# Sparse and local attention heads: narrower compressed scores, the local mask on VectorE, and the norms of query and key applied later

## The diff under test

The compressed part is cut at the last position that the tile can see, (t + 1) x 32 columns, in scores, maximum, replacement, exponentials, selection and scaling. The mask product shrinks to the last 32 compressed columns; the local mask is added by VectorE in the instruction that takes the maximum. The rotation no longer multiplies by the norms: the query's norm becomes the scale of the exponentials (and of the negated maximum), and GpSimd multiplies the rotated key by its own. Rotation is done in the step of the eviction, as one product for query and key together. The clamp and doubling of the sums stays only in tile 0, without the doubling; the factor 0.5 goes into the eviction of the context. The reciprocal comes after the wait for the next scores.

```diff
         def end_col(t):
-            return SPARSE + P * (((t + 1) * P // RATIO + P - 1) // P)
+            return SPARSE + (t + 1) * P // RATIO
...
 # TensorE
-                        nc.tensor.matmul(ps[:, bank, lo:hi], identb[:], mask[:, t, lo:hi], start=True, stop=False)
...
-                        nc.tensor.matmul(ps[:, bank, SPARSE:hi], q, ckT[:, 0:hi - SPARSE], start=False,
+                        nc.tensor.matmul(ps[:, bank, SPARSE:hi], q, ckT[:, 0:hi - SPARSE], start=True, stop=False)
+                        nc.tensor.matmul(ps[:, bank, hi - P // RATIO:hi], identb[:], ends[:], start=False,
                                          stop=True).then_inc(scores_done, 1)
...
 # VectorE
+            nc.vector.memset(probs[:], 0.0).then_inc(cleared, 1)
...
-                    m = n - 1
+                    m = n
-                        dve.wait_ge(rstd_ready, i)
-                        for j in range(2):
-                            r = rs[:, m % 2, j:j + 1]
-                            row = qkv[:, m % V_RING, j * DA:(j + 1) * DA]
-                            nc.vector.scalar_tensor_tensor(turn[:, m % 2, j, :], row, r, straight[:, j, m % T, :],
-                                                           ALU.mult, ALU.mult)
-                            ins = nc.vector.scalar_tensor_tensor(
-                                cross[:, m % 2, j, :].rearrange("p (b c) -> p b c", b=2),
-                                row[:, 0:ROT_A].rearrange("p (b c) -> p b c", b=2)[:, ::-1, :], r,
-                                crossed[:, j, m % T, :].rearrange("p (b c) -> p b c", b=2), ALU.mult, ALU.mult)
-                        ins.then_inc(rope_ready, 1)
+                        if m >= 2 or not first:
+                            dve.wait_ge(flipped, i - 1)
+                        dve.wait_ge(qkv_ready, i + 1)
+                        row = qkv[:, m % V_RING, 0:2 * DA].rearrange("p (j c) -> p j c", j=2)
+                        nc.vector.tensor_tensor(turn[:, m % 2], row, straight[:, :, m % T, :], ALU.mult)
+                        nc.vector.tensor_tensor(
+                            cross[:, m % 2].rearrange("p j (b c) -> p j b c", b=2),
+                            row[:, :, 0:ROT_A].rearrange("p j (b c) -> p j b c", b=2)[:, :, ::-1, :],
+                            crossed[:, :, m % T, :].rearrange("p j (b c) -> p j b c", b=2), ALU.mult).then_inc(rope_ready, 1)
...
-                        nc.vector.tensor_scalar(sums[:, m % 2, :], sums[:, m % 2, :], 1e-9, 2.0, ALU.max, ALU.mult).then_inc(sums_ready, 1)
-                        dve.wait_ge(sums_ready, i - 3)
+                        if t == 0:
+                            nc.vector.tensor_scalar(sums[:, m % 2, :], sums[:, m % 2, :], 1e-9, 1.0, ALU.max, ALU.mult).then_inc(sums_ready, 1)
+                            dve.wait_ge(sums_ready, pair * 2 + m // T + 1)
+                        if live(n - 3, first, last):
+                            dve.wait_ge(scores_done, i - 2)
                         nc.vector.reciprocal(recip[:, m % 2, :], sums[:, m % 2, :]).then_inc(recip_ready, 1)
...
-                        nc.vector.tensor_reduce(negmax[:, m % 2, 0:1], ps[:, bank, lo:SPARSE], AX.X, ALU.max, negate=True)
-                        nc.vector.max(tops[:, m % 2, :], ps[:, bank, SPARSE:hi]).then_inc(tops_ready, 1)
+                        nc.vector.tensor_tensor_reduce(masked[:, m % 2, lo:SPARSE], ps[:, bank, lo:SPARSE], near[:, lo:SPARSE], 1.0,
+                                                       MASKED, ALU.add, ALU.max, tops[:, m % 2, 0:1])
+                        nc.vector.max(tops[:, m % 2, 1:9], ps[:, bank, SPARSE:hi]).then_inc(tops_ready, 1)
                         dve.wait_ge(tops_ready, i - 2)
-                        nc.vector.tensor_scalar(negmax[:, m % 2, 1:2], tops[:, m % 2, 0:1], -1.0, -MASKED * 1e-10,
-                                                ALU.mult, ALU.min)
+                        dve.wait_ge(rstd_ready, i - 2)
+                        nc.vector.tensor_scalar(negmax[:, m % 2, :], tops[:, m % 2, 0:2], rs[:, t, 0:1], -1.0,
+                                                ALU.mult, ALU.mult).then_inc(negated, 1)
+                        # tile 0 alone: the clamp of negmax in a second instruction
...
 # GpSimd, after the addition of the cross part and the two steps that make rs
+                        nc.gpsimd.tensor_tensor(turn[:, n % 2, 1, :], turn[:, n % 2, 1, :], rs[:, n % T, 1:2].to_broadcast([P, DA]),
+                                                ALU.mult).then_inc(turn_ready, 1)
...
 # ScalarE
-                        nc.scalar.activation(probs[:, m % 2, lo:SPARSE], ps[:, bank, lo:SPARSE], ACT.Exp,
-                                             bias=negmax[:, m % 2, 0:1], accum_out=sums[:, m % 2, 0:1])
+                        nc.scalar.activation(probs[:, m % 2, lo:SPARSE], masked[:, m % 2, lo:SPARSE], ACT.Exp,
+                                             bias=negmax[:, m % 2, 0:1], scale=rs[:, t, 0:1], accum_out=sums[:, m % 2, 0:1])
                         nc.scalar.activation(expo[:, m % 2, 0:hi - SPARSE], ps[:, bank, SPARSE:hi], ACT.Exp,
-                                             bias=negmax[:, m % 2, 1:2]).then_inc(exp_ready, 1)
+                                             bias=negmax[:, m % 2, 1:2], scale=rs[:, t, 0:1]).then_inc(exp_ready, 1)
```

More of the change, by code:

```diff
@@ L246, in sb @@
             return ctx.enter_context(nc.sbuf_tensor("a_" + name, shape, dt))
-        mask = sb("mask", [P, T, BANK], BF16)
+        masked = sb("masked", [P, 2, 2 * P])
         wcmp, wcmp_wide, bcmp = sb("wcmp", [P, K]), sb("wcmpw", [P, K, P]), sb("bcmp", [P, 1])
@@ L261, in sparse_and_local @@
         bias = sb("bias", [P, 2, 3 * DA])
+        near, ends = sb("near", [P, 2 * P]), sb("ends", [P, P // RATIO], BF16)
         consts_in, wcmp_in, wkv_in, mask_in, wo_in = (sem("a_" + n) for n in ("consts", "wcmp", "wkv", "mask", "wo"))
@@ L309, in _ @@
                 sp.dma_start(a["bias"][:, s], d["bqkv"][s:s + 1, :].to_broadcast([P, 3 * DA])).then_inc(w_in[s], 16)
-            sp.dma_start(a["mask"][:], d["mask_a"]).then_inc(mask_in, 16)
+            sp.dma_start(a["near"][:], d["near_a"]).then_inc(mask_in, 16)
+            sp.dma_start(a["ends"][:], d["ends_a"]).then_inc(mask_in, 16)
             sp.dma_start(a["wo"][:], d["wo"]).then_inc(wo_in, 16)
@@ L424, in heads @@
 def heads(nc, sem, d, a):
-    x, xp, spare, ps, ident, identb, mask, straight, crossed, ckT, ckv, wo, bo, half_power, eps, wo_in, mask_in, tables_ready = (
-        a[n] for n in ("x", "xp", "spare", "ps", "ident", "identb", "mask", "straight", "crossed", "ckT", "ckv", "wo", "bo",
+    x, xp, spare, ps, ident, identb, masked, near, ends, straight, crossed, ckT, ckv, wo, bo, half_power, eps, wo_in, mask_in, tables_ready = (
+        a[n] for n in ("x", "xp", "spare", "ps", "ident", "identb", "masked", "near", "ends", "straight", "crossed", "ckT", "ckv", "wo", "bo",
                        "half_power", "eps", "wo_in", "mask_in", "tables_ready"))
@@ L436, in heads @@
         sem("h_" + n) for n in ("flip", "flipr", "scor", "tops", "stat", "exp", "pick", "sums", "rec"))
-    scaled, probs_flipped, probsT_ready, ctx_done, ctx_ready, ms_ready = (
-        sem("h_" + n) for n in ("scal", "pflip", "pT", "ctxd", "ctxr", "ms"))
+    scaled, probs_flipped, probsT_ready, ctx_done, ctx_ready, ms_ready, negated, added, cleared = (
+        sem("h_" + n) for n in ("scal", "pflip", "pT", "ctxd", "ctxr", "ms", "neg", "add", "clear"))
     w, wp, bias, w_in, high_ready, split_ready = (a[n] for n in ("w", "wp", "bias", "w_in", "high_ready", "split_ready"))
@@ L446, in heads @@
         qkv = sb("qkv", [P, V_RING, 3 * DA])
-        ssq, ms, rs = sb("ssq", [P, 2, 2]), sb("ms", [P, 2, 2]), sb("rs", [P, 2, 2])
+        ssq, ms, rs = sb("ssq", [P, T, 2]), sb("ms", [P, 2, 2]), sb("rs", [P, T, 2])
         cross = sb("cross", [P, 2, 2, ROT_A])
         qkT = sb("qkT", [P, KV_RING, 2, P])
-        tops, negmax = sb("tops", [P, 2, 8]), sb("negmax", [P, 2, 2])
+        tops, negmax = sb("tops", [P, 2, 9]), sb("negmax", [P, 2, 2])
         probs = sb("probs", [P, 2, BANK])
@@ L463, in end_col, with keys @@
         def end_col(t):
-            return SPARSE + P * (((t + 1) * P // RATIO + P - 1) // P)
+            return SPARSE + (t + 1) * P // RATIO
         def blocks(t):
-            return range(first_col(t) // P, end_col(t) // P)
+            return range(first_col(t) // P, (end_col(t) + P - 1) // P)
+        def keys(t, b):
+            return min(P, end_col(t) - b * P)
         SPLIT = 4
@@ L509, in _ @@
         def _(pe):
-            pe.wait_ge(mask_in, 16)
+            pe.wait_ge(mask_in, 32)
             def pair_of_heads(pair, first=False, last=False):
@@ L552, in pair_of_heads @@
                         for b in blocks(t):
-                            value = (qkv[:, (m - 1 + b) % V_RING, 2 * DA:3 * DA] if b < 2 else ckv[:, b - 2, DA:2 * DA])
```

(52 more changed lines are left out.)

## The computation

```python
q = apply_rope(rmsnorm(q, qn_w), pos)                # rmsnorm: x * rsqrt(mean(x*x) + eps) * w
ck = apply_rope(rmsnorm(entries @ Wk + bk, kn_w), block_ends); cv = entries @ Wv + bv
sc = where(block_ends <= pos, einsum('bhsd,bcd->bhsc', q, ck) * scale, NEG)
tv, ti = top_k(sc, 8)
e = exp(tv - max(tv)) * (tv > NEG / 2)
pw = e / maximum(e.sum(), 1e-9)                      # ctx_sparse = pw @ cv[ti]
lk = apply_rope(rmsnorm(hidden @ Wlk + blk, kn_w), pos); lv = hidden @ Wlv + blv
sl = where(band, einsum(qc, window(lk)) * scale, NEG)
ctx_local = softmax(sl) @ window(lv)
out = ((ctx_sparse + ctx_local) * 0.5).reshape(...) @ Wo + bo
```

## The kernel as it stood

| what | value |
|---|---|
| time, median of three runs | 1535.11 us (1533.14 to 1536.61) |
| profiled execution, its own time | 1539.35 us |
| its span | 1537.6 us |
| whole span, busy: TensorE, VectorE, ScalarE, GpSimd | 88%, 63%, 58%, 32% |
| stretch of the head loop from 199.8 to 255.8 us, busy: TensorE | 55.15 us |
| VectorE | 53.84 us |
| ScalarE | 50.32 us |
| GpSimd | 27.17 us |
| granted TensorE clock in this stretch | 1.00 |

### Its profile

How to read it: one execution, slowest core, us unless ns; L and a number is a source line. 1 busy time by engine, 2 the same in 40 slices (tenths; PEclk the granted TensorE clock), 3 DMA queues, 4 the chain that set the end, 5 groups by cost and what they waited for, 6 DMA issues and landing times. The chain is left out here.

```text
span 1537.6 us, 27483 instructions
## 1 busy us (share of the span) xinstructions
PE 1352.3 (88%) x9166; PEld 1009.2 (66%) x9166; DVE 971.4 (63%) x3022; ACT 886.0 (58%) x2570; POOL 492.7 (32%) x871
## 2 busy tenths in 40 slices
PE   2599999999999894995899999798797998899789
PEld 1499999999999771893544443586364765455466
DVE  4699999999999225335569994424166346677241
ACT  2289888898998202413367778333574414557631
POOL 3244544445444022452510000353022331123343
PEclk9799999999999996997869999998798889679999
DMA  4010000000100002100000000003000100000000
GB/s 174 4 32 17 17 29 15 31 15 15 31 16 1 1 0 88 70 1 7 1 2 1 2 2 2 1 1 100 0 2 1 42 8 0 2 2 3 2 1 28
DMA packets 20355, 29.51 MB, mean 19 GB/s; under 512 B 3984, under 2 KB 17056, under 8 KB 19872
## 3 DMA queue, kind: packets, MB, share of 16 engines
q1 hardware_dynamic: 20256, 28.23, 5.5%
HBM read 26.91 MB, written 1.05 MB: 18 GB/s over the span
## 5 line engine op out<-in xcount | busy, mean ns | idle before, releaser
L2114 ACT ACTIVATE arena<-ps 128x512 f32<-128x512 f32 (+3 forms) x384 | 184.9, 585 | 59.2 <-PE ps L1848 59.0
L1967 DVE TENSOR_REDUCE btlow<-ps 128x1 f32<-128x512 f32 x256 | 159.4, 684 | 43.9 <-PE ps L1839 43.9
L687 POOL TENSOR_TENSOR xn<-xn,h_cross 128x128 f32<-128x128 f32 x128 | 65.4, 511 | 186.2 <-DVE h_cross L619 186.2
L759 ACT ACTIVATE h_probs<-h_probs,h_recip 128x256 f32<-128x256 f32 (+1 forms) x256 | 108.3, 471 | 14.9 <-DVE h_recip L636 12.6
L694 POOL TENSOR_TENSOR h_rs<-h_ms,a_power 128x2 f32<-128x2 f32 x128 | 90.9, 710 | 10.0
L617 DVE SCALAR_TENSOR_TENSOR xn<-h_qkv,h_rs,arena 128x128 f32<-128x128 f32 x256 | 92.6, 362 | 2.3 <-POOL h_rs L694 2.3
L1839 PE MATMUL ps<-btst 48*128 48x512 f32 x256 | 82.1, 464 | 3.1 <-ACT btst L2077 0.8
L523 PE MATMUL ps<-a_wh,xl 128*128 128x384 f32 x256 | 83.2, 406 | 0.9 <-PEq L285 0.9
L542 PE MATMUL ps<-ident,h_probs 128*128 128x128 f32 x432 | 72.5, 283 | 12.7 <-ACT h_probs L759 11.6
L750 ACT ACTIVATE xn<-h_qkv 128x128 f32<-128x128 f32 x256 | 79.2, 326 | 4.5 <-DVE h_qkv L608 4.5
L733 ACT ACTIVATE h_probs<-ps,h_negmax 128x256 f32<-128x256 f32 (+1 forms) x128 | 59.1, 462 | 34.3 <-DVE xn L651 33.8
(11 more groups left out here) (412 smaller groups left out, 3661.0 us busy)
## 6 DMA issues: line engine op xcount, KB each, us to landing
a_w<-in_wqkv SPq DMA_DIRECT2D x16, 384.0 KB, 3.0
a_bias<-in_bqkv SPq DMA_DIRECT2D x16, 192.0 KB, 3.2
a_wo<-in_wo SPq DMA_DIRECT2D x1, 2048.0 KB, 11.5
f_raw<-in_w_gu SPq DMA_DIRECT2D x4, 512.0 KB, 9.9
i_gu<-in_wq_gu SPq DMA_DIRECT2D x1, 1408.0 KB, 5.9
arena<-in_b_win SPq DMA_DIRECT2D x1, 1280.0 KB, 6.9
x<-in_x SPq DMA_DIRECT2D x1, 1024.0 KB, 5.2
a_mask<-in_mask_a SPq DMA_DIRECT2D x1, 1024.0 KB, 8.3
```

The source lines that it names most:

```text
L759: ins = nc.scalar.activation(probs[:, m % 2, c0:c1], probs[:, m % 2, c0:c1], ACT.Copy, scale=recip[:, m % 2, j:j + 1])
L1967: nc.vector.tensor_reduce(tops[:, h, t, c:c + 1], scores, AX.X, ALU.max).then_inc(piece_read, 1)
L2114: nc.scalar.activation(probs[b % PROBS][:, e, c0:BANK], ps[:, bank_of("st", i), c0:BANK], ACT.Exp, scale=float(DH) ** -0.5).then_inc(exp_r ...
```

## On the chip

The edit cost 0.69% of the run time.

The change made the kernel 0.7% slower: 1547.54 us against 1536.2 us before, a ratio of 1.0069 with a 95% interval of 1.0046 to 1.0092. Times are medians; a ratio is taken over all runs, so it differs a little from that of the two medians. The profiled execution took 1543.13 us with a span of 1541.4 us, 3.8 us longer than the span before; it is one of the shorter runs of the changed kernel.

What follows compares the result with a forecast made beforehand. The prediction took TensorE and VectorE together to bound the head loop and counted the smaller relief, TensorE's: 0.22 us over 128 tiles, 28 us, giving 1507 us, between 1489 and 1525.

Steps and rivals of the forecast that it cites:

- the sum: Head loop: the smaller of two engines' reliefs, TensorE's 0.22 us per tile, over 128 tiles makes 28 us, giving 1507 us.
- VectorE's relief: VectorE per tile: cheaper products and a sums step dropped on seven tiles of eight, about 0.5 us of real relief.
- TensorE as a limit: Head loop: TensorE, busy 55.15 of 56 us, bounds it together with VectorE, so lightening one alone leaves the other in charge.
- GpSimd's extra multiplication: GpSimd: the added multiplication takes an estimated 0.5 us and fits in its idle time.
- TensorE's saving: TensorE: 0.15 to 0.25 us per tile from mask product and compressed scores, plus some short waits for ScalarE's scaling.
- a shorter mask: TensorE's mask product: going from about 448 columns to 32, at 0.42 ns per column, saves 0.17 us.
- 48 fewer columns of scores: TensorE's compressed scores: 48 fewer columns on average, at 106 ns per 128 columns in two records, save 0.08 us.
- the small mask product: TensorE: if this product does not hide its neighbours' weight loads, up to 0.1 us comes back.
- The rival: Reciprocal queued behind the next scores: a chain through three engines costs 0.3 us per tile, 1545 us; chance of slower 0.07.

## Afterwards

### Why the prediction was wrong

**The main cause is a term that the sum did not have.** The change cuts the compressed part to (t + 1) x 32 positions, and so the context products (probabilities times compressed values) contract over 32, 64 or 96 rows in the last block of six tiles of eight, where they took 128. These lines of the change do it:

```diff
-                            value = (... if b < 2 else ckv[:, b - 2, DA:2 * DA])
-                            mm = nc.tensor.matmul(ps[:, CTX, 0:P], value, probsT[:, m % 2, b * P:(b + 1) * P],
+                            rows = keys(t, b)        # min(P, end_col(t) - b * P)
+                            value = (... if b < 2 else ckv[0:rows, b - 2, DA:2 * DA])
+                            mm = nc.tensor.matmul(ps[:, CTX, 0:P], value, probsT[0:rows, m % 2, b * P:(b + 1) * P],
```

The prediction counted the columns of the mask and of the scores and had nothing for the context products. In the trace of the changed kernel the two records over 32 or 64 rows and the two behind them start about 0.21 us apart in place of 0.11 us, some 0.39 us in half of the tiles. Put alone into the kernel before, these row counts took it from 1535.53 to 1551.17 us (ratio 1.0098, 1.0067 to 1.013). Taken out of the changed kernel, which then also sums leftovers of positions that a tile may not see, they brought it from 1547.54 to 1532.46 us, from 0.7% slower than before to 0.2% faster (0.9969 to 0.9995). Of the two parts that were undone singly, this one alone turned the sign.

The Trainium skill, "TensorEngine Tiling (Array Packing)", section "Key Properties", says that changing the tiling mode, not just the tile, drains the engine; its section "Available Configurations" has row tilings of 128, 64 and 32 rows. The trace fits this: records over 96 rows take 274 ns, like those over 128 (275 ns), and those over 64 and 32 rows 322 and 321 ns, with two late starts at the change to 64 or 32 rows and two at the change back. At each change the weight load starts together with its product and not 0.11 us ahead of it. That the lost time is such a drain is the page's word; the runs show the row count.

**VectorE's relief was read right, and so was TensorE as a limit.** A change to TensorE's products alone, the row counts, cost 15.6 us; that VectorE bounded the loop as well was not tested. VectorE's busy time in the 56 us stretch fell from 53.84 to 45.99 us, near the 0.5 us per tile that was counted. In the changed kernel it waits 57.4 us for TensorE's scores between 60 and 500 us. GpSimd's extra multiplication took 414 ns and fitted, as was said: TensorE waited 0.9 us for GpSimd there.

**TensorE's saving was mis-sized even without the rows.** The forecast was 0.15 to 0.25 us per tile, and 0.22 us in the sum, from a shorter mask and 48 fewer columns of scores, less up to 0.1 us for the small mask product. Going by starts, the wide mask product had taken 0.11, 0.16 or 0.22 us at 256, 384 or 512 columns, 0.18 us on the mean of the eight tiles, near the 0.17 us that was counted. Half of the 48 columns lie below 128, where they save nothing: with the small product left out, from the first score record to the second pair of projection records it is 0.59 us at 32 columns and 0.57 us at 128. The rest of them save 0.04 us per tile. And the small product costs 0.02 us at 32 columns and 0.10 us at 256 (0.89 against 0.79 us), some 0.09 us on the mean. That leaves about 0.13 us per tile, or 17 us, an estimate from these starts, in place of 28 us.

**ScalarE was left out of the sum, and it became the next limit.** The sum took all of TensorE's relief as time. With whole rows the change gave 3 us of the estimated 17 (1535.53 to 1532.46 us), and TensorE's own wait for ScalarE's scaled probabilities rose to 16.7 us, from 7.1 us in the kernel before and 2.7 us in the changed one. With the small mask product left out as well, the kernel took 1527.12 us (the intervals overlap), and that wait grew to 22.7 us. The local exponential over 256 columns had grown from 476 to 600 ns, the compressed one from 467 to 546 ns. With whole rows and a constant scale in place of the query's norm they took 508 and 454 ns, and the kernel 1522.47 in place of 1532.46 us. The Trainium skill, "ScalarE: Activation LUTs", section "What ACT_TABLE_LOAD costs", gives about 93 ns for each operand of one value per partition; the trace agrees with 92 ns, twice per tile.

**The rival was too large, and its time came near by luck.** The prediction named the reciprocal behind the next scores as the way to 1545 us, at 0.3 us per tile. The kernel did end at 1547.54 us, but mostly for the row counts: with the reciprocal back in front, it took 1540.3 us, 7 us or 0.05 us per tile less and still 0.3% slower than before. With whole rows the reciprocal in front gave 4 us, where the intervals overlap. Whole rows (15 us), and then, each alone on top of them, the constant scale (10 us), no small mask product (5 us) and the reciprocal (4 us), add up to 34 of the 40 us between forecast and result. They were not all measured together, so this is a tally and no proof.

### What to carry to other kernels

Before an operand is cut to what is needed, see which dimension of each matmul shrinks: fewer streamed columns saved time here down to 128, while fewer contracted rows saved none and at 32 or 64 rows cost the neighbours too. A TensorE that is busy 99% with no idle time booked can still be losing a fifth of a microsecond per record pair, as here, so compare starts with starts. Ask also which engine would stand next in the way: here a saving on TensorE turned into waiting for ScalarE. And when work moves between engines as a per-row scale, price the operand on the engine that takes it.

### What the runs showed of the hardware

Two fp32 matmul records over 32 or 64 rows between fp32 records over 128 rows cost about 0.39 us in all (0.29 us where a bf16 record came behind them), and two over 96 rows cost nothing. In a stream where each record has its own weight load, a pair of fp32 score records over 32 columns took as long to what followed as one over 128 (0.59 and 0.57 us). A product of 32 bf16 columns, with 0.03 us to the next start, cost 0.10 us in all behind records of 256 columns. A per-row scale lengthens an exponential by 92 ns at 256 columns, for input from SBUF (600 against 508 ns) and from PSUM (546 against 454 ns) alike. A masked maximum that adds two tensors and also writes the masked scores took 412 ns where the plain maximum took 417 ns, and the next instruction started 0.34 us after its start in both, though a read of the accumulator (83 ns) comes with it.
